# Attention one-hots of eight messages on ScalarE, ties settled one step of the loop sooner, seven output transfers

## Chip, core and metric

The kernel runs on one core of a Trainium2 chip. The metric is the device time of one execution in microseconds, the lower the better. A core has five engines that run side by side and meet at semaphores: TensorE (PE, with its weight loads as PEld), VectorE (DVE), ScalarE (ACT), GpSimd (POOL) and SyncE (SP), which here only issues transfers.

## What is computed

Two graph layers and two feed-forward layers on 3125 nodes of 256 features. The change touches the attention layer's last half and the very end. Cut to these:

```python
# attention over 50000 edges (sorted by dst), 8 heads of 32
logits = einsum('ehd,ehd->eh', q[dst], k[src]) / sqrt(32)
expv = exp(logits - segment_max(logits, dst)[dst])
agg = segment_sum((expv / segment_sum(expv, dst)[dst])[:, :, None] * v[src], dst)
x = x + layernorm(h0 + gelu(agg + h0 @ Wskip + bskip)) * gamma + beta   # h0 = layernorm(x)
# last layer: the nodes with the largest router weights get a feed-forward
weights = z @ wr + br                       # z = layernorm(x)
_, idx = top_k(weights, k)                  # ties: the lower index first
sel_idx = idx[:, :k - 1]
y = (gelu(z @ w1 + b1) @ w2 + b2) * weights
out = x + where(node in sel_idx, y, 0) + z
```

## The kernel before

**Attention.** The edges lie in 416 slots of 128 edges, each slot with targets in one block of 128 nodes. GpSimd gathers keys and values of a slot's sources (`indirect_dma_start`, L1809) into a ring of 38 slots; a gather may overwrite a slot once its message has been made (`msg_set`). The other engines work in 26 steps of 16 slots (`STEPS`, `U`), software-pipelined in an order written out by hand: in pass i of the loop, step i gets its logits, step c = i - 1 its running maximum, weights and first eight messages, and step e = i - 2 its last eight.

- TensorE: `fetch` takes the queries of a pair of slots by a product with transposed one-hots `oht` (L1843) and waits for `oht_set`. `sum_up` (L1864, L1866) adds one slot's messages to its targets: a product of the one-hots `oh` (edge by target, f32) with `msg`. It waits for `oh_ready`, for `msg_set` and for `taken`. L1917 turns the logits of a step, L1907 the maxima `MT` back.
- VectorE (`step`, from L2031): `multiply` (L1988) and `reduce` (L1997) make logits, `message` (L2025) makes messages for two slots out of values and weights, the scans L2039, L2045, L2086 and L2093 carry the maxima along the edges, L2101 subtracts them, `turned_one_hots` (L2006) makes `oht` for the next step, L2111 corrects the running sum and waits until TensorE has done all products of the step before, and `one_hots` (L2012) makes eight of a step's sixteen `oh` at a time: `lane` (0 to 127 along the free axis) compared with `dl`, the edge's target within its block. The front eight (`one_hots(c, 0)`) stand between `multiply(i, 4)` and the scan L2093, the rear eight (`one_hots(c, 1)`) at the end of the step.
- ScalarE: `take` (L1936) copies a finished sum out of PSUM, one for each slot. L1949 picks ends, L1956 and L1967 are the exponentials for the factor and for the weights `wx`, L1961 copies the growth, L1973 the turned logits that L2039 waits for.
- SyncE loads the rows `dlrow` and the breaks `brk` for later steps.

**The end.** TensorE runs the feed-forward in 13 steps of two blocks (`PAIRS`; the last has one block). VectorE meanwhile counts, for each node, the larger weights (L2544), then settles ties: a column `top_col` (L2557) is turned on TensorE (`turn_top`, L2430), reduced, shared out (`share_top`, L2434), and the ties before each node are counted (`count_ties`, L2438, L2439). These three stand around and inside step `TIE_AT` = 11, the twelfth. From L2567 to L2574 follow small operations that give `coef`. Then VectorE adds y times `coef` to X block by block (`add_y`, L2581), each when GpSimd has added the bias to y (`y_ready`, L2521), and SyncE stores block by block (L2508) in a loop that waits for `x_set`; the last block of 53 rows has L2511.

## Time and profile before

| | us |
|---|---|
| median of three timed runs | 2055.31 |
| lowest, highest | 2054.57, 2062.44 |
| profiled run | 2055.77 |
| its span in the trace | 2053.8 |
| attention loop in it, first scan L2039 to the last product | 1166.2 to 1767.7 |
| last phase, to the end of the span | from about 1855 |

Over the whole span TensorE is busy 77%, VectorE 63%, ScalarE 31%, GpSimd 37%. These are means over stages with different limits; in the attention loop VectorE is busy 91% and GpSimd 78% of the time. A span starts at 0 with the program's first instruction, and times of rows are counted from there.

### The profile page before, as it was taken

The numbers are of one execution on the slowest core, as the hardware profiler recorded it, in microseconds if no ns is written. First come the engines' busy times: TensorE is split into PE (matmuls) and PEld (weight loads), VectorE is DVE, ScalarE is ACT, GpSimd is POOL, SyncE is SP. The second block draws the span as 40 slices with busy tenths as digits, with TensorE's granted clock in tenths as the row PEclk, the third lists the DMA queues.
The fourth block names the chain that finished last, engine by engine and source line by source line (L and its number), as shares of the span: only waits on it lengthen the run. The fifth ranks groups of instructions, "written<-read, shape, count | busy, mean of one in ns | idle before, by whom it ended". The sixth has DMA issues, their size and how long they took to land. (4 is left out here: it accounts for less than half of the span.)

```text
span 2053.8 us, 35348 instructions
## 1 busy us (share of the span) xinstructions
...
## 2 busy tenths in 40 slices
...
GB/s 152 39 157 193 122 113 87 49 198 193 222 157 31 97 59 64 64 64 51 102 120 85 212 221 216 207 210 206 219 214 210 208 213 152 119 0 31 4 0 62
DMA packets 117283, 263.04 MB, mean 128 GB/s; under 512 B 23806, under 2 KB 67187, under 8 KB 116731
## 3 DMA queue, kind: packets, MB, share of 16 engines
...
HBM read 198.15 MB, written 63.49 MB: 127 GB/s over the span
## 5 line engine op out<-in xcount | busy, mean ns | idle before, releaser
L1809 POOL DMA_INDIRECT early<-kv_d,src_i x198 | 226.9, 1146 | 167.9 <-POOLq L1733 107.9
L1866 PE MATMUL a_pm<-a_msg,a_oh 128*128 128x264 f32 x832 | 286.9, 459 | 0.1
L1936 ACT ACTIVATE a_total<-a_pm x416 | 162.4, 390 | 363.7 <-PE a_pm L1866 324.6
L1843 PE MATMUL a_pq<-a_Q,a_oht 128*128 x1248 | 202.8, 297 | 43.3 <-DVE a_oht L2006 24.4
L1843 PEld LDWEIGHTS a_pq<-a_Q,a_oht 128*128 128x128 bf16 x1248 | 124.8, 102 | 132.7 <-issue 100.4
L311 PE MATMUL b_pc<-G,X 128*128 128x384 bf16 x925 | 196.4, 326 | 0.0
L582 ACT ACTIVATE X<-b_pb 128x400 bf16<-128x400 f32 x296 | 148.5, 504 | 116.1 <-PE b_pb L922 115.7
L754 DVE TENSOR_TENSOR early<-iota_k,slot_key 128x1600 bf16<-128x1600 bf16 x148 | 146.4, 989 | 55.1 <-PE b_pb L922 54.8
L922 PE MATMUL b_pb<-early,oh_b 128*128 128x200 bf16 x1184 | 155.9, 253 | 16.0 <-DVE early L754 11.1
L1809 POOL DMA_INDIRECT X<-kv_d,src_i x130 | 142.9, 1099 | 39.6 <-issue 39.3
L1866 PEld LDWEIGHTS a_pm<-a_msg,a_oh 128*128 128x128 f32 x832 | 135.1, 204 | 31.7 <-issue 7.3
L1585 DVE TENSOR_TENSOR m_hid<-m_ph,m_b 128x512 f32<-128x512 f32 x56 | 38.7, 692 | 172.1 <-PE m_ph L1514 172.1
L922 PEld LDWEIGHTS b_pb<-early,oh_b 128*128 x1184 | 109.9, 98 | 60.2 <-issue 25.9
L1997 DVE TENSOR_REDUCE a_L<-a_qk 128x16 f32<-128x512 f32 x208 | 139.6, 671 | 2.0
L311 PE MATMUL e_pc<-G3b,c_ring 128*128 128x384 bf16 x825 | 139.5, 326 | 0.0
L1203 POOL MEMSET X<- 128x512 f32 x1 | 0.5, 526 | 353.5 <-PE e_pc L311 353.5
L1864 PE MATMUL a_pm<-a_none,identb 128*128 128x4 bf16 x416 | 72.6, 174 | 54.6 <-issue 29.3
L1809 POOL DMA_INDIRECT late<-kv_d,src_i x88 | 99.1, 1126 | 26.8 <-issue 25.6
...
L311 PEld LDWEIGHTS e_pc<-G3b,c_ring 128*128 128x128 bf16 x825 | 80.8, 98 | 49.5
L1514 PE MATMUL m_ph<-m_w,m_zt 128*128 x224 | 107.0, 601 | 0.1
L1529 PE MATMUL m_py<-m_w,m_ht 128*128 x448 | 106.0, 380 | 0.8 <-ACT m_ht L1566 0.8
...
## 6 DMA issues: line engine op xcount, KB each, us to landing
...
```

Of the source, the lines that this page charges most:

```text
L311: last = nc.tensor.matmul(pc[n % 2][:, 0:PARTS * HID], counts[:, a_, :], G3[:, a_, :], start=(a_ == 0), stop=(a_ == SB - 1))
L582: nc.scalar.activation(c_held[:, j % HELD, :, lo:lo + NPB * W].rearrange("p a (s w) -> p s a w", w=W), pb[n % 4][:, 0:NPB * KEYS].rearrang ...
L754: nc.vector.tensor_tensor(key_ring[:, u % 4, :, :].rearrange("p n (c d) -> p n c d", d=2), iota_k[:, :].rearrange("p (c d) -> p c d", d=2) ...
L922: last = nc.tensor.matmul(pb[n % 4][:, s * KEYS:(s + 1) * KEYS], oh_b[:, h * P:][:, bass.ds(at[k], P)], key_ring[:, u % 4, 2 * k + h, :], ...
L1514: last = nc.tensor.matmul(phid[k][:, :], zt[:, k, c, :], w1[:, bass.ds(at + c * EH, EH)], start=(c == 0), stop=(c == KC - 1))
L1529: last = nc.tensor.matmul(py[k][:, 0:D], ht[:, k, c, :], w2[:, bass.ds(at + c * D, D)], start=(c == 0), stop=(c == HC - 1))
L1809: pool.indirect_dma_start(kvr[g % KV // 2][:, g % 2, :], None, kv_d[:, :], bass.IndirectOffsetOnAxis(ap=src_i[:, g:g + 1], axis=0))\
L1843: done = nc.tensor.matmul(pq[p % PQ][:, k, :], oht[:, i % 2, 2 * j + k, :], q_rows[:, m * D:][:, bass.ds(where[k], D)], start=(k == 0 and ...
L1864: nc.tensor.matmul(pm[:, VW:][:, bass.ds(banks["ahead"][k % 8], 4)], identb[:, :], none[:, 0:4], start=True, stop=False, skip_group_check= ...
L1866: nc.tensor.matmul(pm[:, bass.ds(banks["at"][k % 8], VW)], oh[:, k, :], msg[:, s % MSGS, :], start=False, stop=False, skip_group_check=Tru ...
L1936: nc.scalar.activation(total[:, bass.ds(banks["to"][k % 8], VW)], pm[:, bass.ds(banks["of"][k % 8], VW)], ACT.Copy).then_inc(taken, 1)
L1997: nc.vector.tensor_reduce(L[:, i % 2, 2 * j:2 * j + 2, :], qk[:, p % 2, :, :].rearrange("p k (n d) -> p k n d", d=HD), AX.X, ALU.add)\
```

## The change

`one_hots(c, 0)` is taken out of VectorE's step. ScalarE makes the same eight one-hots: `apart` writes |dl - lane| for one slot (Abs with scale -1 and the slot's `dl` as bias) into `oh`, in four pairs behind takes 9, 10, 12 and 13 of the step before; `one_hots` then turns all eight at once into max(0, 1 - that) (Relu, in place, 128x1024) behind take 14. The rear eight stay on VectorE. The semaphore `oh_ready` is split: `oh_ready` now comes from ScalarE's Relu, `oh_rear` from VectorE; `apart_set` counts the Abs. In the last phase `TIE_AT` becomes 10, and the three tie products stand in the middle of that step's first layer, behind that layer, and between the two blocks of its second layer. SyncE stores blocks 0 to 5, 6 to 11, 12 to 16, 17 to 19, 20 to 21 and 22 to 23 with one transfer each, and the short last block as before. The diff, without the renaming lists:

```diff
@@ -1858,7 +1858,7 @@
                                 banks["ahead"] = load_at(2, s, 8, PE_ONLY, 3 * BANK)
                             if k == 0:
                                 pe.wait_ge(corrected, c + 1)
-                            pe.wait_ge(oh_ready, 2 * c + 1 + k // (U // 2))
+                            pe.wait_ge(oh_ready if k < U // 2 else oh_rear, c + 1)
                             wait_count(pe, taken, s - 1)
                             pe.wait_ge(msg_set, s // 2 + 1)
                             nc.tensor.matmul(pm[:, VW:][:, bass.ds(banks["ahead"][k % 8], 4)], identb[:, :], none[:, 0:4], start=True,
@@ -1936,6 +1936,21 @@
                             nc.scalar.activation(total[:, bass.ds(banks["to"][k % 8], VW)],
                                                  pm[:, bass.ds(banks["of"][k % 8], VW)], ACT.Copy).then_inc(taken, 1)
 
+                    def apart(c, lo, hi):
+                        if not 0 <= c < STEPS:
+                            return
+                        wait_count(act, product, U * (c - 1) + U // 2)
+                        for k in range(lo, hi):
+                            nc.scalar.activation(oh[:, k, :], lane[:, :], ACT.Abs, scale=-1.0,
+                                                 bias=dl[:, U * c + k:U * c + k + 1]).then_inc(apart_set, 1)
+
+                    def one_hots(c):
+                        if not 0 <= c < STEPS:
+                            return
+                        act.wait_ge(apart_set, U // 2 * (c + 1))
+                        part = oh[:, 0:U // 2, :]
+                        nc.scalar.activation(part, part, ACT.Relu, scale=-1.0, bias=ones[:, 0:1]).then_inc(oh_ready, 1)
+
                     act.wait_ge(blank_set, 1)
                     act.wait_ge(cleared, 9)
                     for i in range(STEPS + 2):
@@ -1948,19 +1963,26 @@
                             for n, at in enumerate((0, P - 1)):
                                 nc.scalar.activation(ends[:, n, :], of_slot[:, :], ACT.Copy, scale=MT[:, at:at + 1])\
                                     .then_inc(ends_set, 1)
-                        take(e, 9, 11)
+                        take(e, 9, 10)
+                        apart(c, 0, 2)
+                        take(e, 10, 11)
+                        apart(c, 2, 4)
                         take(e, 11, 12)
                         if on:
                             act.wait_ge(grown_set, c + 1)
                             wait_count(act, at_first_set, c)
                             nc.scalar.activation(factor[:, :], grown[:, :], ACT.Exp, scale=SCALE).then_inc(factor_set, 1)
                         take(e, 12, 13)
+                        apart(c, 4, 6)
                         if on:
                             act.wait_ge(factors, c + 1)
                             wait_count(act, corrected, c)
                             nc.scalar.activation(grow[:, :], p_grow, ACT.Copy).then_inc(grow_set, 1)
                         take(e, 13, 14)
-                        take(e, 14, 16)
+                        apart(c, 6, 8)
+                        take(e, 14, 15)
+                        one_hots(c)
+                        take(e, 15, 16)
                         if on:
                             act.wait_ge(less_set, c + 1)
                             wait_count(act, msg_set, PR * c)
@@ -2006,12 +2028,12 @@
                         nc.vector.tensor_scalar(oht[:, i % 2, :, :], dlrow[:, :, :], number[:, 0:1], None, ALU.is_equal)\
                             .then_inc(oht_set, 1)
 
-                    def one_hots(c, half):
-                        wait_count(dve, product, U * (c - 1) + U // 2 * (half + 1))
-                        at = slice(U // 2 * half, U // 2 * (half + 1))
+                    def one_hots(c):
+                        wait_count(dve, product, U * c)
+                        at = slice(U // 2, U)
                         nc.vector.tensor_tensor(oh[:, at, :], lane[:, :].unsqueeze(1).broadcast_to([P, U // 2, P]),
-                                                dl[:, U * c + U // 2 * half:U * c + U // 2 * (half + 1)].unsqueeze(2)
-                                                .broadcast_to([P, U // 2, P]), ALU.is_equal).then_inc(oh_ready, 1)
+                                                dl[:, U * c + U // 2:U * c + U].unsqueeze(2).broadcast_to([P, U // 2, P]),
+                                                ALU.is_equal).then_inc(oh_rear, 1)
 
                     def message(c, lo, hi):
                         if not 0 <= c < STEPS:
@@ -2087,8 +2109,6 @@
                                 .then_inc(start_chain, 1)
                         multiply(i, 4)
                         if on:
-                            one_hots(c, 0)
-                        if on:
                             dve.wait_ge(start_chain, 3 * c + 3)
                             nc.vector.tensor_tensor_scan(MT[:, ::-1], brk[:, half, P:0:-1], MT[:, ::-1], starts[:, 1:2], ALU.add,
                                                          ALU.max).then_inc(mt_set, 1)
@@ -2119,7 +2139,7 @@
                         reduce(i, 7)
                         message(c, 6, 8)
                         if on:
-                            one_hots(c, 1)
+                            one_hots(c)
 
                     nc.vector.memset(none[:, :], 0.0).then_inc(cleared, 1)
                     nc.vector.memset(share8[:, :], 1.0 / HEADS).then_inc(cleared, 1)
@@ -2380,7 +2400,7 @@
                      "tie_step", "tie_back", "y_ready", "w_sum"))
                 block = ph2.enter_context(nc.Block())
                 LAST = FULL + 1 - 2 * (PAIRS - 1)
-                TIE_AT = PAIRS - 2
+                TIE_AT = PAIRS - 3
                 WOVEN = 2
 
                 def woven(n):
@@ -2404,7 +2424,7 @@
                             pe.wait_ge(zt_set, 2 * n + 2)
                         for h in range(FC):
                             if ties and h == FC // 2:
-                                share_top()
+                                turn_top()
                             wait_count(pe, h_gelu, FC * n + h - 3)
                             for c in range(KC):
                                 last = nc.tensor.matmul(ps_h[h % 4][:, 0:blocks * P], r_w1[:, c, h * P:(h + 1) * P],
@@ -2414,8 +2434,10 @@
                             if weave:
                                 turn(woven(n) + h + 2)
                         if ties:
-                            count_ties()
+                            share_top()
                         for m in range(blocks):
+                            if ties and m:
+                                count_ties()
                             wait_count(pe, y_copied, 2 * n + m - 1)
                             for h in range(FC):
                                 pe.wait_ge(h_gelu, FC * n + h + 1)
@@ -2449,8 +2471,8 @@
                         step(n)
 
                     pe.wait_ge(wt_set, 1)
-                    turn_top()
                     step(TIE_AT, ties=True)
+                    step(PAIRS - 2)
                     step(PAIRS - 1, LAST)
 
                 @block.scalar
@@ -2503,13 +2525,13 @@
                     sp.wait_ge(w_out, 16)
                     sp.dma_start(every[:, :], w_d.rearrange("(o b) p -> o (b p)", o=1).broadcast_to([P, NODES]))\
                         .then_inc(every_in, 16)
-                    with sp.Fori(0, FULL) as b:
-                        sp.wait_ge(x_set, b + 1)
-                        sp.dma_start(out[bass.ds(b * P, P), :], X[:, bass.ds(b, 1), :].rearrange("p o f -> p (o f)"))\
-                            .then_inc(x_out, 16)
+                    ends = [0, 6, 12, 17, 20, 22, FULL]
+                    for lo, hi in zip(ends, ends[1:]):
+                        sp.wait_ge(x_set, hi)
+                        sp.dma_start(rows(out[0:FULL * P, :], hi)[:, lo:hi, :], X[:, lo:hi, :]).then_inc(x_out, 16)
                     sp.wait_ge(x_set, FULL + 1)
                     sp.dma_start(out[FULL * P:N, :], X[0:TAIL, FULL, :]).then_inc(x_out, 16)
-                    sp.wait_ge(x_out, 16 * (FULL + 1))
+                    sp.wait_ge(x_out, 16 * len(ends))
 
                 @block.gpsimd
                 def _(pool):
```

Order of VectorE in a middle step, from the scan L2086 on (L2108 after), a_qk being multiply and a_msg message. Before:

```order
L2086 SCALAR_TENSOR_TENSOR a_MT<-a_brk,a_starts,a_MT 128x128
L1988 TENSOR_TENSOR a_qk<-a_pq,X 128x512
L2012 TENSOR_TENSOR a_oh<-lane,dl 128x1024
L2093 SCALAR_TENSOR_TENSOR a_MT<-a_brk,a_starts,a_MT 128x128
L1997 TENSOR_REDUCE a_L<-a_qk 128x16
L2025 TENSOR_TENSOR a_msg<-early,a_wx 128x528
L1988 TENSOR_TENSOR a_qk<-a_pq,X 128x512
L2101 TENSOR_TENSOR a_less<-a_L,a_pb 128x128
```

After (lines 22 further down):

```order
L2108 SCALAR_TENSOR_TENSOR a_MT<-a_brk,a_starts,a_MT 128x128
L2010 TENSOR_TENSOR a_qk<-a_pq,early 128x512
L2113 SCALAR_TENSOR_TENSOR a_MT<-a_brk,a_starts,a_MT 128x128
L2019 TENSOR_REDUCE a_L<-a_qk 128x16
L2047 TENSOR_TENSOR a_msg<-late,a_wx 128x528
L2010 TENSOR_TENSOR a_qk<-a_pq,early 128x512
L2121 TENSOR_TENSOR a_less<-a_L,a_pb 128x128
```

What moved: a_oh is gone from between multiply and the next scan, and all that follows stands one place nearer.

Order of ScalarE in a middle step, from take 12 (its register write is the ISA row ahead of it, not shown) to the weights' exponential (a_total is a take, a_grow the growth). Before:

```order
L1936 ACTIVATE a_total<-a_pm 128x264
L1961 ACTIVATE a_grow<-a_pb 128x8
L1936 ISA
L1936 ACTIVATE a_total<-a_pm 128x264
L1936 ISA
L1936 ACTIVATE a_total<-a_pm 128x264
L1936 ISA
L1936 ACTIVATE a_total<-a_pm 128x264
L1967 ACTIVATE a_wx<-a_less 128x128
```

After:

```order
L1936 ACTIVATE a_total<-a_pm 128x264
L1944 ACTIVATE a_oh<-lane,dl 128x128 x2
L1980 ACTIVATE a_grow<-a_pb 128x8
L1936 ISA
L1936 ACTIVATE a_total<-a_pm 128x264
L1944 ACTIVATE a_oh<-lane,dl 128x128 x2
L1936 ISA
L1936 ACTIVATE a_total<-a_pm 128x264
L1952 ACTIVATE a_oh<-a_oh,ones 128x1024
L1936 ISA
L1936 ACTIVATE a_total<-a_pm 128x264
L1989 ACTIVATE a_wx<-a_less 128x128
```

What moved: four of the Abs and the Relu now stand ahead of takes 13, 14 and 15 and of a_wx; four more stand behind takes 9 and 10.

Order of TensorE at the end, behind the loop over feed-forward steps (r_pt is written by the three tie products). Before:

```order
L2430 MATMUL r_pt<-ident,r_top_col 1x128
L2410 MATMUL r_ps_h<-r_zt_all,late 128x256 x8
L2434 MATMUL r_pt<-r_top_one,ones 128x1
L2410 MATMUL r_ps_h<-r_zt_all,late 128x256 x8
L2438 MATMUL r_pt<-r_last_of,before 128x26
L2439 MATMUL r_pt<-r_last_of,ones 128x26
L2422 MATMUL r_ps_y<-late,r_ht 128x256 x16
L2410 MATMUL r_ps_h<-r_zt_all,late 128x128 x16
L2422 MATMUL r_ps_y<-late,r_ht 128x256 x8
```

After:

```order
L2430 MATMUL r_ps_h<-r_zt_all,late 128x256 x8
L2452 MATMUL r_pt<-ident,r_top_col 1x128
L2430 MATMUL r_ps_h<-r_zt_all,late 128x256 x8
L2456 MATMUL r_pt<-r_top_one,ones 128x1
L2444 MATMUL r_ps_y<-late,r_ht 128x256 x8
L2460 MATMUL r_pt<-r_last_of,before 128x26
L2461 MATMUL r_pt<-r_last_of,ones 128x26
L2444 MATMUL r_ps_y<-late,r_ht 128x256 x8
L2430 MATMUL r_ps_h<-r_zt_all,late 128x256 x16
L2444 MATMUL r_ps_y<-late,r_ht 128x256 x16
L2430 MATMUL r_ps_h<-r_zt_all,late 128x128 x16
L2444 MATMUL r_ps_y<-late,r_ht 128x256 x8
```

What moved: the tie products stand in step 10, which is unrolled now as steps 11 and 12 are, and step 11 has none.

## Rows read from the trace of the kernel before

How to read them. Windows: the stretch and its length, then busy time (and instructions) of PE, PEld, DVE, ACT and POOL, the granted clock, the DMA engines' busy share and GB/s. Timeline: start, duration, engine, line, operation, output<-inputs, how many; in brackets the engine's idle time before it and what ended that. Waits: who waited <- for whom, us in total, times, longest. Groups: line, operation, shapes, how many | busy us, mean ns | idle before. A line's summary: duration in ns (least/median/most), then first and last start.

**Rows 1.** Two neighbouring steps, then the 24 steady ones: windows, busy time by engine.

```profile
1513.83:1537.22 23.39, 19.91 (x110) 13.33 (x109) 21.01 (x43) 7.14 (x23) 18.57 (x16) 0.93 0.74 210
1537.22:1559.60 22.38, 18.77 (x110) 12.35 (x109) 20.99 (x42) 7.19 (x23) 17.72 (x16) 1.00 0.73 208
1188.87:1741.11 552.24, 468.08 (x2580) 308.12 (x2578) 503.04 (x1007) 172.50 (x529) 429.86 (x378) 0.96 0.73 208
```

**Rows 2.** VectorE's timeline in the step 1513.83 to 1537.22.

```profile
1523.43 1.20 DVE L2012 TENSOR_TENSOR a_oh<-lane,dl 128x1024 f32<-128x1024 f32 x1
1524.56 0.47 DVE L2093 TENSOR_TENSOR_SCAN a_MT<-a_brk,a_starts,a_MT 128x128 f32<-128x128 f32 x1
...
1527.54 0.73 DVE L2006 TENSOR_SCALAR a_oht<-a_dlrow,number 128x2048 bf16<-128x2048 bf16 x1
1528.34 0.44 DVE L2111 TENSOR_TENSOR a_pm<-a_pm,a_grow 128x264 f32 x1
1528.69 0.74 DVE L2025 TENSOR_TENSOR a_msg<-early,a_wx 128x528 f32<-128x528 f32 x1
...
1537.22 0.42 DVE L2039 TENSOR_TENSOR_SCAN a_MT<-a_brk,a_LT 128x128 f32<-128x128 f32 x1 [1.68 <-ACT a_LT L1973]
```

**Rows 3.** TensorE's timeline in the same step, around its end.

```profile
1527.44 0.69 PE L1866 MATMUL a_pm<-a_msg,a_oh 128*128 128x264 f32 x2
1529.00 0.92 PE L1843 MATMUL a_pq<-a_Q,a_oht 128*128 x6 [0.86 <-DVE a_oht L2006]
1531.27 0.18 PE L1864 MATMUL a_pm<-a_none,identb 128*128 128x4 bf16 x1 [1.35 <-issue]
```

**Rows 4.** Waits from 1200 to 1740 us: total, times, longest.

```profile
PE a_pq L1843 <- DVE a_oht L2006: 19.1, 23, 0.9
...
PEld a_pb L1907 <- DVE a_MT L2093: 3.7, 17, 0.4
```

**Rows 5.** ScalarE's timeline in the same step.

```profile
1524.32 0.39 ACT L1936 ACTIVATE a_total<-a_pm  x1
...
1527.72 0.39 ACT L1936 ACTIVATE a_total<-a_pm  x1 [1.75 <-PE a_pm L1866]
1528.00 0.30 ACT L1967 ACTIVATE a_wx<-a_less 128x128 f32<-128x128 f32 x1
```

**Rows 6.** ScalarE's groups of instructions, the forms nearest to the new ones.

```profile
L1213 ACT ACTIVATE early<-early,dinv 128x128 f32<-128x128 f32 x25 | 7.8, 387 | 13.6 <-DVE early L1249 13.6
...
L259 ACT ACTIVATE G3b<-early 128x640 bf16<-128x640 f32 x5 | 3.7, 736 | 0.2
```

**Rows 7.** GpSimd's gathers: the line's summary, and one in the timeline.

```profile
L1809 POOL DMA_INDIRECT early<-kv_d,src_i x198: 942/949/2333, 1138.2 to 1705.3; - x198
L1809 POOL DMA_INDIRECT X<-kv_d,src_i x130: 942/949/2268, 1171.5 to 1732.7; - x130
...
1523.21 2.25 POOL L1809 DMA_INDIRECT early<-kv_d,src_i  x1 [0.30 <-issue]
```

**Rows 8.** All engines' timeline of the last 60 us, then SyncE's last wait.

```profile
1996.06 0.18 DVE L2557 TENSOR_REDUCE r_top_col<-r_coef 128x1 f32<-128x26 f32 x1
...
2003.51 7.07 PE L2410 MATMUL r_ps_h<-r_zt_all,late 128*128 x32
...
2025.43 0.19 DVE L2567 COPY r_tie_count<-r_pt 128x26 f32<-128x26 f32 x1 [3.57 <-PE r_pt L2439]
...
2027.43 14.62 DVE L2581 SCALAR_TENSOR_TENSOR X<-r_y,r_coef,X  x25 [0.47 <-DVE r_coef L2574]
2028.13 21.09 SPq L2508 DMA_DIRECT2D out_x<-X  x24
...
2039.95 0.63 POOL L2521 TENSOR_TENSOR r_y<-r_y,late 128x256 f32<-128x256 f32 x1 [6.14 <-ACT r_y L2485]
2049.44 0.28 SPq L2511 DMA_DIRECT2D out_x<-X  x1
...
SPq L2353 <- DMA out_x<-X: 3.7, 1, 3.7
```

4 lines of the change are left out of this document (2 added, 2 removed).

## The prediction

> **What bounds the kernel now.** The page first: the span is 2053.8 us in a run of 2055.8 (the median of the three timed runs is 2055.3). Two stretches are touched: the attention loop, and the last 30 us. I read each in the timeline, engine by engine, and then its waits.
>
> *Attention.* The loop makes 26 steps. [rows 1] holds two neighbouring steps and the 24 steady ones together: 552.24 / 24 = 23.0 us a step, in which VectorE is busy 21.0 and TensorE 18.8 to 19.9. One step takes 22.38 us with the granted clock at 1.00, the one ahead of it 23.39 at 0.93; VectorE does the same work in both, so the difference is TensorE's, and TensorE's order of work, not VectorE's load alone, sets the step. [rows 2] and [rows 3] show where the two engines meet. VectorE ends the turned one-hots (L2006) at 1528.27; TensorE, whose last product of the step ended at 1528.13, starts the first fetch only at 1529.00, 0.86 us idle with L2006 named. 1.35 us of "issue" follow before the next product (it loads 16 registers there). Further on VectorE waits itself: 1.68 us ahead of L2039, for ScalarE's copy of a transpose that TensorE makes late. So the loop runs: VectorE from L2039 to L2006 without a pause worth the name, then TensorE from the fetch to the transpose, then VectorE again. [rows 4] counts it over the steady stretch: 19.1 us in 23 waits on L2006 (0.83 each) and 3.7 us in 17 on L2093 (0.16 a step over 23).
>
> *A second runner.* GpSimd's 416 gathers run from 1138.2 to 1732.7 with medians of 949 and 0.30 us between them [rows 7], 1.25 us each, and yet take 594.5 / 415 = 1.43 us on average, 22.9 us for 16. That is the step's own length: the gathers are as near to being the bound as the arithmetic.
>
> *The end.* In [rows 8] the column of tie candidates is ready at 1996.06, but its first transpose stands ahead of the twelfth step, so the coefficients come at about 2027 and the 25 additions start at 2027.43. SyncE issues its 24 transfers of 128 KB over 21.09 us (0.90 us each) and the last, short one at 2049.44, while the additions ended at 2042.05 (2027.43 + 14.62). SyncE's loop ends last.
>
> **Part 1, the front one-hots leave VectorE.** Removed: one L2012 per step, 1.20 us, of which 1.13 is pitch (1523.43 to 1524.56, where L2093 starts right behind it). It lies inside the stretch from L2039 to L2006, so L2006 would end 1.13 us earlier, at 1527.14. TensorE can't use it all. Its own last product ends at 1528.13 and no fetch can pass it; I leave 0.1 us for the handover, so of 0.83 us about 0.73 goes; with the 0.16 at L2093, 0.89 us a step. What is late next is TensorE itself, and L2111, which waits for that same last product: it stood at 1528.34 and stays 0.2 us behind 1528.13. VectorE then idles about 1 us there, which costs nothing while the fetch no longer waits. 25 steps have such a fetch: 25 x 0.89 = 22 us. If TensorE could follow entirely, VectorE's 26 x 1.13 = 29 us would be the ceiling.
>
> **Part 2, what ScalarE takes on.** Per step eight ACTIVATE of 128x128 with a bias column and one of 128x1024. The trace has no such Abs; the nearest rows are L1213 (128x128 with one column as operand, 0.387 us) and, at the cheap end, the exponential of 128x128 at 0.30 [rows 5, 6]. For the wide one I go on from 128x640 at 0.736 [rows 6] with 0.87 ns an element, the slope between that row and the 0.30 at 128: 1.07 us, and at proportion as the upper end 1.18. Per step 8 x 0.387 + 1.07 = 4.2 us, on an engine with 7.1 of 23.4 us busy [rows 1]. Pairs lie in gaps: the tightest place is from the copy at 1524.32 (ends 1524.71) to the one at 1527.72 [rows 5]. It must now hold two Abs, the one copy that stood in it, and the Relu: 0.77 + 0.39 + 1.07, and 0.4 that I allow for waits on its own semaphores, = 2.6 of 3.0 us. So the copy at 1527.72 and the exponential at 1528.00 keep their place, by 0.4 us. Queued behind the Relu are just these two, and behind them VectorE's message (L2025 at 1528.69), behind that the product of 1531.27. That product would move to about 1530.5 and the message ends at 1529.43: another 1.1 us of cover. The front one-hots themselves are ready near 1527.4, three microseconds ahead of their product. Cost taken: nothing; bounds 0 and, with every term at its upper end (Abs 0.62, twice the exponential's), 0.2 us late, under the cover. A gain can't come from it.
>
> The Trainium skill (ScalarE: Activation LUTs, What ACT_TABLE_LOAD costs) gives 280 ns + 0.833 ns an element with a pointer bias; by it, as an estimate, the Relu takes 1.13 us and the tight place has 0.3 us left instead of 0.4.
>
> **Part 3, clock.** Steps at 1.00 and 0.93 differ by 1.01 us; the 24 steps average 23.01 against 22.38 at full clock, so 15 us in all is lost to the lower level. What comes ahead of the slow stretch in the step of 23.39 is the pair of idles, 0.86 and 1.35 us. With the first gone the share may shrink: between 0 and 15 us. It can't show in full, because of the next part.
>
> **Part 4, gathers.** A gather beside a front one-hot is long: 2.25 us at 1523.21, where L2012 starts at 1523.43 [rows 2, 7]. Without it, it would be 0.95, 1.30 us less; where a one-hot falls between two gathers it costs them nothing. The gathers' whole excess over 1.25 us is 594.5 - 415 x 1.25 = 76 us, 2.9 a step, for two one-hots and all else; I give the front one 1.0 of it, 26 us in all, between 0 and 34. The gathers would then need 21.9 us for 16 and end near 1706. With 22.9 against steps of 23.0 they build up no lead now, so the attention phase can't gain much more than they do. I take 22 from TensorE and 3 of the clock's 15: **25 us**, just under that ceiling.
>
> One page speaks against the change's full worth. The Trainium skill says (SBUF — State Buffer, Who interferes with whom) that a tensor_tensor with both inputs in SBUF holds back only GpSimd work that reads SBUF, and infers that descriptor generation isn't held. Taken so, no gather shortens, and the first rival holds. The trace sides with its first half, not with the inference: the 2.25 us gather lies beside L2012, which has two SBUF inputs.
>
> **Part 5, ties in the eleventh step.** The transpose of the top column goes to the middle of the step that starts at 2003.5 [rows 8], at 2007.0, 11 us after its input; the share at 2010.5; the count between the two halves of the second layer, 2014.0. From count to first addition is 2.0 us now (2025.43 to 2027.43), so additions begin at 2016.5, 10.9 us earlier. At 14.6 / 25 = 0.6 us they are through block 21 at 2030, and then wait for y: block 24 is added behind GpSimd's row at 2039.95 (ends 2040.58), so until 2041.2. The same four small products move from one step to the one ahead; nothing is gained or lost by that. Alone, this part wins nothing, since SyncE would still need 21 us from its start; that start is what moves.
>
> **Part 6, seven transfers.** The big ones need additions 5, 11, 16, 19, 21 and 23, which end at 2020, 2024, 2027, 2029, 2030 and 2034.5. The last short one follows the last addition by 0.2 us: 2041.4 instead of 2049.44, **8.0 us**. From its issue to the end of the span is 4.4 us now (3.7 of it the wait for landing, [rows 8]). I keep these. Could the bytes be late? 3.2 MB over 20 us is 160 GB/s from 2020; the loop now moves 128 KB per 0.90 us, 145 GB/s. If 145 were the ceiling, the end would slip by 1 to 2 us: gain 6 to 8.
>
> **Sum.** 2055.8 - 25 - 8.0 = 2022.8 against the profiled run, 0.5 less against the median: 2022.
>
> **Rivals.**
> 1. *The gathers keep their pace*: something else than L2012 makes them long. Speaks for it: 16 of them take as long as a step now; against it: the long gather beside L2012. Attention gains what lead they have, which I put at 1 us at most, the end 8: 2046.3. Chance 0.06. (The inference in the Trainium skill's SBUF — State Buffer, Who interferes with whom, would lead here.)
> 2. *ScalarE or VectorE's new wait eats a part*: a copy late by more than its cover in every step, or TensorE dropping to the lower level more often (1.0 us a step, up to 12 more steps). Attention gains 2 to 12 us: 2035 to 2045. Chance 0.08.
> 3. *ScalarE becomes the loop's bound, slower than before.* Place: the stretch 1524.7 to 1527.7. With x us too much there, the message ends at 1529.43 + x, and part 1 is gone once that passes today's product at 1531.27: x = 1.84. The 8 us of the end are eaten as well from x = 2.15 (26 x 0.31), and since two Abs lie in the place with 0.4 us to spare, that is an Abs of 0.39 + 2.55 / 2 = 1.66 us. At 1.9 us each x is 2.6: 26 x 0.78 - 8 = 12 us slower, 2067. A reload of tables for each change from Exp to Abs would do it; the order of instructions has none inside the loop, and no other row comes near such a price. Chance 0.02.
> 4. *All of the clock comes back and gathers save 1.3 each*: 29 us or more from attention, 2018 and down to 2010. Below 2014: 0.03.
>
> The forecast, 2014 to 2035, has 0.81. The range is that case's: its ends are VectorE's ceiling plus a little (29 + 8 = 37, and 4 for what of the clock or of the gathers comes on top) and an attention gain of 13 with the end's lower bound. A measurement of this kernel tells about 0.5% (10 us) from no change, so 2045 and below is faster: 0.81 + 0.08 + 0.03 = 0.92; rival 1 is within: 0.06; rival 3: 0.02.
>
> **What would show it.** Right: L2039's pitch near 22.0; the wait of the fetch on L2006's successor near 0.1 us; VectorE idle 1 us ahead of the correction; exactly one gather over 1.9 us per step instead of two, the last starting near 1706; the additions starting 10.9 us earlier than now against the start of their phase, SyncE's last issue within 0.3 us of the last addition. Wrong: a pitch of 22.9 with VectorE waiting on gathers (rival 1); ScalarE's copies starting straight behind Abs or Relu with TensorE waiting on them (rivals 2 and 3); an Abs above 0.6 us; a last transfer issued late.

## The result, and the profile after

The changed kernel takes 2010.06 us (median of four runs, 2008.39 to 2014.22) against 2056.54 (four runs of before, 2054.57 to 2062.44): a ratio of 0.9772 with a 95% interval of 0.9747 to 0.9798. It is faster, as forecast, but by 46 us where 33 were forecast; the time lies 4 us below the lower end of the range, 2014.

The profiled run took 2010.08 us, its span is 2008.4, 45.4 less than before. The first scan of the loop comes 1.8 us later, its first step is 0.4 shorter; the rest is in three places, and the first one holds the surprise. Windows of the changed kernel, columns as in [rows 1]: two steps at full clock and the next with some of it lost, the 24 steady steps, and the drain from the last scan L2061 (the old L2039) to the last product.

```profile
1556.53:1577.89 21.36, 18.89 (x112) 12.56 (x110) 19.84 (x41) 10.77 (x32) 16.79 (x16) 1.00 0.77 214
1577.89:1599.04 21.15, 18.64 (x108) 12.30 (x107) 19.81 (x43) 10.26 (x32) 16.28 (x17) 1.00 0.79 232
1599.04:1621.50 22.46, 20.14 (x110) 13.36 (x109) 19.82 (x43) 10.49 (x32) 17.27 (x18) 0.92 0.78 228
1190.24:1707.81 517.57, 458.84 (x2579) 304.57 (x2578) 474.13 (x983) 252.68 (x745) 387.34 (x377) 0.97 0.77 221
1707.81:1729.65 21.84, 18.31 (x90) 11.54 (x88) 12.37 (x28) 14.61 (x42) 0.00 (x0) 1.00 0.00 1
```

| part of the span, us | before | after | difference |
|---|---|---|---|
| up to the first scan, and the first step | 1188.87 | 1190.24 | +1.4 |
| 24 steady steps | 552.24 | 517.57 | -34.7 |
| drain: last scan to last product | 26.6 | 21.8 | -4.8 |
| last product to SyncE's last issue | 281.7 | 274.4 | -7.3 |
| that issue to the end of the span | 4.4 | 4.4 | 0 |

A step now takes 21.57 us on average, not 23.01. There are two kinds of step: those whose products of `sum_up` all run at full clock (0.7 us a pair), and those in which some pairs take 1.2 us. The former went from 22.39 us (11 of 24) to 21.23 (16 of 24), the latter from 23.53 to 22.25. So 24 x 1.16 = 27.8 us come from the order of the work, and what lies above full clock fell from 552.24 - 24 x 22.39 = 14.9 us to 517.57 - 24 x 21.23 = 8.1, 6.8 us more.

The handover between VectorE and TensorE, which the forecast rested on, in the step that begins at 1577.89. TensorE's timeline of the changed kernel, answering to [rows 3]:

```profile
1589.13 0.38 PE L1907 MATMUL a_pb<-ident,a_MT 128*128 128x128 f32 x2
1589.46 0.91 PE L1843 MATMUL a_pq<-a_Q,a_oht 128*128 x6
...
1591.04 0.69 PE L1866 MATMUL a_pm<-a_msg,a_oh 128*128 128x264 f32 x2
1591.88 0.94 PE L1843 MATMUL a_pq<-a_Q,a_oht 128*128 x6
1594.18 0.17 PE L1864 MATMUL a_pm<-a_none,identb 128*128 128x4 bf16 x1 [1.36 <-issue]
...
1615.67 1.20 PE L1866 MATMUL a_pm<-a_msg,a_oh 128*128 128x264 f32 x2
```

The fetch at 1591.88 has no idle bracket: the 0.86 us of waiting for the turned one-hots is gone. The 1.36 us of issue before the next product is not. The last row, from the next step, is the first pair of products behind such an idle at the lower level: 1.20 us, not 0.69. VectorE's timeline at the same place, answering to [rows 2]:

```profile
1590.42 0.73 DVE L2028 TENSOR_SCALAR a_oht<-a_dlrow,number 128x2048 bf16<-128x2048 bf16 x1
1591.94 0.44 DVE L2131 TENSOR_TENSOR a_pm<-a_pm,a_grow 128x264 f32 x1 [0.79 <-PE a_pm L1866]
```

VectorE is now early, and waits 0.79 us ahead of the correction for TensorE's last product. ScalarE's timeline there, answering to [rows 5]:

```profile
1589.43 0.39 ACT L1936 ACTIVATE a_total<-a_pm  x1 [0.29 <-PE a_pm L1866]
1589.72 1.14 ACT L1952 ACTIVATE a_oh<-a_oh,ones 128x1024 f32<-128x1024 f32 x1
1591.32 0.39 ACT L1936 ACTIVATE a_total<-a_pm  x1 [0.46 <-PE a_pm L1866]
1591.60 0.30 ACT L1989 ACTIVATE a_wx<-a_less 128x128 f32<-128x128 f32 x1
```

The take behind the Relu still waits for TensorE, so nothing was late. ScalarE's two new groups over the 24 steps, columns as in [rows 6]:

```profile
L1944 ACT ACTIVATE a_oh<-lane,dl 128x128 f32<-128x128 f32 x192 | 65.5, 392 | 0.0
L1952 ACT ACTIVATE a_oh<-a_oh,ones 128x1024 f32<-128x1024 f32 x24 | 27.4, 1141 | 0.0
```

Waits from 1200 to 1700 us, answering to [rows 4], in which L2028 (the turned one-hots) no longer appears:

```profile
DVE a_pm L2131 <- PE a_pm L1866: 19.9, 23, 1.2
...
POOL early L1809 <- DVE a_msg L2047: 5.7, 17, 0.8
```

The gathers' summary, answering to [rows 7]:

```profile
L1809 POOL DMA_INDIRECT early<-kv_d,src_i x198: 942/949/2011, 1139.8 to 1668.4; - x198
L1809 POOL DMA_INDIRECT X<-kv_d,src_i x130: 942/949/2008, 1173.0 to 1693.2; - x130
```

VectorE waits for no landed gather in that stretch (2.2 us in 4 waits in the profile of before), and GpSimd waits for messages to free the ring: the gathers are ahead, not behind. Their 416 issues take 553.4 us, 1.33 each, where the forecast allowed them 1.37 and they had 1.43. The end, answering to [rows 8]:

```profile
1958.86 0.18 DVE L2579 TENSOR_REDUCE r_top_col<-r_coef 128x1 f32<-128x26 f32 x1
...
1977.97 0.18 DVE L2589 COPY r_tie_count<-r_pt 128x26 f32<-128x26 f32 x1 [3.58 <-PE r_pt L2461]
...
1980.43 13.64 DVE L2603 SCALAR_TENSOR_TENSOR X<-r_y,r_coef,X  x23 [0.46 <-DVE r_coef L2596]
1983.96 13.66 SPq L2531 DMA_DIRECT2D out_x<-X  x6
...
2003.53 0.48 DVE L2603 SCALAR_TENSOR_TENSOR X<-r_y,r_coef,X 128x256 f32<-128x256 f32 x1 [6.32 <-POOL r_y L2543]
2004.05 0.26 SPq L2533 DMA_DIRECT2D out_x<-X  x1
```

The last issue stands 0.04 us behind the end of the last addition, which waited 6.32 us for y.

### The profile page after: what moved, and what is told of

Same layout as the page of the kernel before. It is cut to its first block and busy times, and to the rows that moved or that the text cites. A ratio compares the mean times of both kernels' runs of the same rounds, so it can differ in the third digit from the quotient of the medians.

```text
span 2008.4 us, 35401 instructions
## 1 busy us (share of the span) xinstructions
PE 1574.5 (78%) x8997; PEld 1136.5 (57%) x8998; DVE 1273.0 (63%) x2670; ACT 731.7 (36%) x1821; POOL 711.3 (35%) x798
## 5 line engine op out<-in xcount | busy, mean ns | idle before, releaser
L1866 PE MATMUL a_pm<-a_msg,a_oh 128*128 128x264 f32 x832 | 276.1, 445 | 0.2
L1809 POOL DMA_INDIRECT early<-kv_d,src_i x198 | 201.9, 1020 | 168.3 <-POOLq L1733 107.8
L1843 PE MATMUL a_pq<-a_Q,a_oht 128*128 x1248 | 198.6, 292 | 20.7 <-DVE a_oht L2028 6.0
L1809 POOL DMA_INDIRECT X<-kv_d,src_i x130 | 135.0, 1038 | 40.6 <-issue 35.4
L1866 PEld LDWEIGHTS a_pm<-a_msg,a_oh 128*128 128x128 f32 x832 | 130.3, 197 | 30.4 <-issue 3.7
L311 PEld LDWEIGHTS b_pc<-G,X 128*128 128x128 bf16 x925 | 87.2, 98 | 23.3
```

Source lines behind the costliest of these rows:

```text
L311: last = nc.tensor.matmul(pc[n % 2][:, 0:PARTS * HID], counts[:, a_, :], G3[:, a_, :], start=(a_ == 0), stop=(a_ == SB - 1))
L1809: pool.indirect_dma_start(kvr[g % KV // 2][:, g % 2, :], None, kv_d[:, :], bass.IndirectOffsetOnAxis(ap=src_i[:, g:g + 1], axis=0))\
L1843: done = nc.tensor.matmul(pq[p % PQ][:, k, :], oht[:, i % 2, 2 * j + k, :], q_rows[:, m * D:][:, bass.ds(where[k], D)], start=(k == 0 and ...
L1866: nc.tensor.matmul(pm[:, bass.ds(banks["at"][k % 8], VW)], oh[:, k, :], msg[:, s % MSGS, :], start=False, stop=False, skip_group_check=Tru ...
```

## Experiments

In every case the number is the median of four to ten runs, and the ratio is against runs of before on the same chip. Steps and drains are read from one profile each. Two theories run through the expectations. Theory 1: TensorE's chain sets the step, through where VectorE's work stands in it. Theory 2: VectorE's load, or the pace of the gathers, sets it.

### Which part brought what

The attention part alone, each half of the end alone, and both halves. In the first, `TIE_AT` and the order of the three tie products, and SyncE's loop over 24 blocks, are as before; the other three are the kernel before with (cut)

```diff
-                TIE_AT = PAIRS - 2
+                TIE_AT = PAIRS - 3
...
-                    with sp.Fori(0, FULL) as b:
-                        sp.wait_ge(x_set, b + 1)
...
+                    ends = [0, 6, 12, 17, 20, 22, FULL]
+                    for lo, hi in zip(ends, ends[1:]):
```

the first hunk (with its tie products), the second, or both.

> The changed kernel with the end of before: ties settled in the twelfth step, 24 transfers. It isolates the attention loop. The two traces put 34.7 us of the difference into the 24 steady steps, 0.4 into the first, 4.75 into the drain behind the last scan and 7.3 into the end; so if the parts add up, this kernel takes 2056.5 - 38 = 2018 us (0.981). If the 46 us came partly from the two ends helping each other (an earlier start of the output meeting other transfers, say), it would lie above 2022 or below 2014. The forecast on record gave the attention loop 25 us: 2031. The pitch of a step at full clock should be 21.2 us as in the changed kernel, and the last additions again be followed by SyncE's late loop, some 7.4 us before the last issue.

> Before with the ties in the eleventh step and the seven transfers; the attention loop is that of before. The forecast's working says -8.0 us (the last issue 0.2 us behind the last addition instead of 8 behind it), with bounds of 6 and 8; the changed kernel's trace says -7.3 from the last product of attention to the last issue. So 2048.5 to 2049.5. A rival: if the drain's 4.75 us belongs to the end (less output still in flight, another clock behind the loop), this kernel takes about 2044. The loop should stay at 22.4 us a step at full clock.

> Before with only the seven transfers in place of 24. The additions still start where they do now (2027.43 in the trace of before) and end at 2042.05; seven issues then follow the additions directly and the last goes out about 0.3 us behind the last addition, near 2042.3 instead of 2049.44: -7 us if the transfers' bytes keep up, 2049.5. Its rival: the bytes are the bound. Then 3.2 MB in 15 us (213 GB/s against 145 in the loop of before) would not land in time; at 145 GB/s the last would land about 22 us behind the first addition, where it lands now, and nothing is won. The forecast's working (part 5) says the two parts together give 8.0; if this one gives 7 alone, the ties' move is worth 1 us or less.

> Before with only the ties settled in the eleventh step. Additions start some 10.9 us earlier (at about 2016.5 of before's time). SyncE's loop needs 21.1 us for its 24 issues: from 2017.3 it would be through at 2038.4, but blocks 22 to 24 come with y at 2034.5 and 2040.6, so the last issue would follow the last addition at about 2041.5: -8 us as well. The forecast's text says that alone this part wins nothing since SyncE still needs 21 us from its start; read strictly by that sentence, it gives 0, read by its next half sentence (the start is what moves), up to 8. Near 2048.5 the two parts are substitutes for each other; near 2056.5 only the transfers count; in between, the loop of issues is slowed by what else runs in the eleventh and twelfth step.

| kernel | us | ratio, 95% interval | 24 steps | last product to span's end |
|---|---|---|---|---|
| before, same chip | 2058.7 | | 552.2 | 286.1 |
| attention alone | 2017.6 | 0.9799 (0.9768 to 0.9829) | 516.1 | 288.0 |
| both ends alone | 2050.8 | 0.9965 (0.9941 to 0.9990) | 559.2 | 279.3 |
| transfers alone | 2047.2 | 0.9954 (0.9932 to 0.9976) | 551.3 | 280.7 |
| ties alone | 2049.0 | 0.9952 (0.9931 to 0.9973) | 550.6 | 279.7 |
| changed | 2010.1 | 0.9772 (0.9747 to 0.9798) | 517.6 | 278.7 |

By the ratios attention brings 2.0% or 41 us (35 to 48) and the end 0.35% or 7 us (2 to 12): they add up, and the excess over the forecast is all in attention. In the last column, one profile each but free of the loop's scatter, either half of the end alone wins nearly what both win. VectorE's and SyncE's timeline with the transfers alone, then with the ties alone:

```profile
2027.13 14.63 DVE L2581 SCALAR_TENSOR_TENSOR X<-r_y,r_coef,X  x25 [0.47 <-DVE r_coef L2574]
2030.65 11.11 SPq L2509 DMA_DIRECT2D out_x<-X  x6
2041.81 0.35 SPq L2511 DMA_DIRECT2D out_x<-X  x1
```

```profile
2015.02 21.09 SPq L2510 DMA_DIRECT2D out_x<-X  x24
2037.41 0.48 DVE L2583 SCALAR_TENSOR_TENSOR X<-r_y,r_coef,X 128x256 f32<-128x256 f32 x1 [6.32 <-POOL r_y L2523]
2037.92 0.28 SPq L2513 DMA_DIRECT2D out_x<-X  x1
```

With the ties alone, the 24 issues end at 2036.11 and the last block's y comes after that: the slow loop is hidden. The two halves are substitutes, and behind both stands GpSimd's last y.

### VectorE's time, or its second input?

What was removed had two properties: 1.2 us of VectorE ahead of the turned one-hots, and two SBUF inputs beside the gathers. Four kernels take them apart. Into the changed kernel goes, at the place of the old one-hots, either a sum (one SBUF input) or a comparison (two) of 1024 elements with an unused result. The comparison has two waits more, which guard the buffer it writes and aren't shown:

```diff
                        if on:
+                            nc.vector.tensor_reduce(spare[:, :], lane[:, :].unsqueeze(1).broadcast_to([P, U // 2, P]), AX.X, ALU.add)
```

```diff
+                            nc.vector.tensor_tensor(qk[:, 1, :, :].rearrange("p k d -> p (k d)").bitcast(BF16)
+                                                    .rearrange("p (n d) -> p n d", d=P),
+                                                    lane[:, :].unsqueeze(1).broadcast_to([P, U // 2, P]),
+                                                    dl[:, U * c:U * c + U // 2].unsqueeze(2).broadcast_to([P, U // 2, P]),
+                                                    ALU.is_equal).then_inc(spared, 1)
```

Or one of them stands behind the turned one-hots of the next step: the front one-hots themselves (the kernel before with both ends, and one call moved), and the sum.

```diff
-                            one_hots(c, 0)
...
                        turned_one_hots(i + 1)
+                        if on:
+                            one_hots(c, 0)
```

> The changed kernel with a VectorE instruction put back where the front one-hots stood: a sum over 1024 elements read from one 128x128 table (one SBUF input, result unused), of about the same length as the removed one (1.2 us). Theory 1 (TensorE waits for VectorE's chain, so VectorE's time alone counts): all of the attention's gain in a step goes again, about 1.1 us x 25 = 28 us plus what the clock loses with the idle at the fetch: 2038 to 2048. Theory 2 (the gathers were the bound, and a one-hot with two SBUF inputs beside them holds them back): an instruction with one input costs the gathers nothing, so the loop stays near 21.3 us a step: 2010 to 2018. If the clock alone is what comes and goes, steps at full clock keep 21.23 and only their number changes.

> As the kernel with the sum, but the instruction put back is a comparison of two SBUF inputs over 1024 elements, as the removed one was, its result (16-bit, unused) into the buffer of products that is free there. Theory 1: as the sum, 2038 to 2048, apart from a difference in the two instructions' lengths times 25. Theory 2: the gathers beside it are long again (2.0 to 2.3 us instead of 0.95) and it costs 25 us or more over the kernel with the sum. So the difference between the two kernels, freed of the difference of their lengths, is the price of what VectorE's second input does to GpSimd's gathers: 0 by theory 1, 15 us or more by theory 2.

> Before with both parts of the end, and the front one-hots still on VectorE, but one place later: behind the turned one-hots of the next step (which TensorE's fetch waits for) and ahead of the correction. VectorE's work and the gathers' disturbance are those of before; only the place on VectorE's queue differs. Theory 1 (TensorE's chain is the bound; what counts is what stands ahead of the turned one-hots): VectorE would idle 0.8 to 1.1 us there in the changed kernel, so most of the gain is had by this alone: of 38 us of attention some 20 to 30, 2018 to 2028. Against it within theory 1: the correction and the message behind it come 1.1 us later, and where these are late for the product of 1531.27, some of it goes: 2025 to 2035. Theory 2 (VectorE's load or its disturbance of the gathers is the bound): attention stays as before, 2049.

> The changed kernel with the sum of 1024 elements (one SBUF input, 1.1 to 1.2 us of VectorE, result unused) behind the turned one-hots of the next step and ahead of the correction, the place that the front one-hots have in the kernel where they only moved. It separates the two things that may have kept that kernel at 2036. If it was VectorE's load and the lateness of what stands behind (correction and messages): the same here, steps of 22 to 22.7 us, 2030 to 2036. If it was the hold of a two-input instruction on the gathers (VectorE waited 28 us for landed gathers there between 1190 and 1690, and 0 in the changed kernel): a one-input sum leaves the gathers alone, steps stay at 21.2 to 21.6 us apart from 0.3 for what VectorE's 0.8 to 1 us of idle time there doesn't cover, and the kernel takes 2010 to 2020.

| us (24 steps) | one SBUF input | two SBUF inputs |
|---|---|---|
| ahead of the turned one-hots | 2045.9 (553.7) | 2050.7 (555.9) |
| behind them | 2013.4 (519.5) | 2035.8 (545.9) |
| neither (changed) | 2010.1 (517.6) | |

The four ratios are 0.9950 (0.9926 to 0.9975), 0.9958 (0.9938 to 0.9977), 0.9794 (0.9770 to 0.9819) and, for the one at the lower right, 0.9888 (0.9865 to 0.9911). First the hold. GpSimd's and VectorE's timeline with the comparison, then with the sum, both ahead:

```profile
1199.02 2.20 POOL L1810 DMA_INDIRECT early<-kv_d,src_i  x1 [0.30 <-issue]
1199.18 1.20 DVE L2116 TENSOR_TENSOR a_qk<-lane,dl 128x1024 bf16<-128x1024 f32 x1
```

```profile
1198.49 0.95 POOL L1810 DMA_INDIRECT early<-kv_d,src_i  x1 [0.30 <-issue]
1198.75 1.20 DVE L2113 TENSOR_REDUCE a_spare<-lane 128x8 f32<-128x1024 f32 x1
```

Same length, same place; between 1190 and 1700 a gather of 1.5 us or more meets the comparison in 13 of 22 steps and the sum in none of 22. In the other 9 steps the longest gather beside the comparison takes 1.35 to 1.43 us.

The comparison also writes 1024 elements where the sum writes 8. That isn't what holds: `multiply` (L1988) writes 512 f32 elements and has its second input in PSUM, and in the profile of before the 42 gathers that lie beside nothing but such multiplications, reductions and one operation on 8 elements take 0.95 us, every one. So VectorE's second SBUF input does hold a gather. The Trainium skill (SBUF — State Buffer, Who interferes with whom) says that an instruction with at most one SBUF input, outside the modes that use both ports, stays out of GpSimd's way and one with two holds GpSimd's reads: this agrees. Its inference that descriptor generation isn't held by the latter doesn't hold for these indirect gathers.

How long a hold is depends on where the gather starts. The rear one-hots with the gather beside them, in the kernel before and in the changed one:

```profile
1557.14 1.21 DVE L2012 TENSOR_TENSOR a_oh<-lane,dl 128x1024 f32<-128x1024 f32 x1
1557.17 2.00 POOL L1809 DMA_INDIRECT X<-kv_d,src_i  x1 [0.30 <-issue]
```

```profile
1597.28 1.21 DVE L2034 TENSOR_TENSOR a_oh<-lane,dl 128x1024 f32<-128x1024 f32 x1
1597.87 1.45 POOL L1809 DMA_INDIRECT early<-kv_d,src_i  x1 [0.30 <-issue]
```

Whether it starts 0.03 us behind the one-hots or 0.59, the gather ends 2.03 to 2.04 us behind their start, some 0.83 behind their end. Between 1190 and 1700, 21 of 22 rear one-hots of before have a gather of 2.0 us beside them; in the changed kernel 4 of 23 do, and the other 19 one of 1.44. The same instruction thus costs GpSimd 1.05 us in one kernel and mostly 0.5 in the other.

But the hold decides next to nothing in the upper row (2 to 5 us, and the two intervals overlap), since there the step is lost with the sum already. TensorE's timeline with the sum ahead, then its waits from 1200 to 1700:

```profile
1481.18 0.92 PE L1844 MATMUL a_pq<-a_Q,a_oht 128*128 x6 [0.31 <-issue]
1484.30 0.91 PE L1844 MATMUL a_pq<-a_Q,a_oht 128*128 x6 [0.87 <-DVE a_oht L2029]
```

```profile
PE a_pq L1844 <- DVE a_oht L2029: 18.4, 22, 0.9
```

The fetch's wait is back, 0.84 us a step as in [rows 4], and with it 0.31 us of issue ahead of the fetch before, which the changed kernel lacks (1589.46). The gathers meanwhile run 11 us ahead of their use. In the lower row it decides nearly everything: 22 us. With the one-hots merely moved, VectorE waits for gathers (same stretch):

```profile
DVE a_qk L1988 <- DMA early<-kv_d,src_i: 13.9, 21, 1.4
...
DVE a_qk L1988 <- DMA X<-kv_d,src_i: 8.3, 13, 1.5
...
DVE a_qk L1988 <- DMA late<-kv_d,src_i: 7.5, 10, 1.7
```

29.7 us in 500, where the sum at the same place has 6.6; TensorE in turn waits 39.5 us for messages, against 15.9. The two kernels of this row differ in one thing more, that the moved ones are the one-hots in use and ScalarE makes none; what ScalarE does is priced below, at nothing.

So before there were two bounds at nearly the same 23 us, of which TensorE's chain was the one that ended last: VectorE hardly waited for a gather. The kernel with both ends alone, 2050.8, is the one to compare with. Taking away one bound alone brings 15 us (moved, 2035.8, with the pitch at full clock at 22.37 as before) or 5 (sum ahead, 2045.9, not clear of noise); taking away both, 37 (sum behind) or 41. "Moved" lies at the upper end of what the first theory expected or above it, and the difference between the comparison and the sum, for which the second wanted 15 us or more, is 5: neither theory alone has the table. VectorE's 1.2 us themselves cost 2 to 3 us, not clear of noise, once they stand where it would idle.

### What ScalarE's and VectorE's remaining one-hots cost

> The changed kernel with ScalarE's eight Abs and one Relu done only for the first step: left out are those of the 25 later steps, so the output is not the reference's. It prices what ScalarE took on. The forecast took its cost as nothing (bounds 0 and 0.2 us late under a cover of 1.1): 2008 to 2012. If the nine instructions delay copies that TensorE waits for, up to 0.5 us a step: 1998. The two rows that would show it are the copy behind the Relu (1591.32, which waits 0.46 us for TensorE) and the exponential at 1591.60.

> The changed kernel with the rear one-hots made only for the first step: left out is their making in the 25 later steps (the products then use the first step's, so the output is not the reference's). It takes another 1.13 us of VectorE and its hold on one gather out of each step, as the change did with the front ones. Theory 1 (what counts is whose chain ends last): in the changed kernel the scan that opens a step (1599.04) starts right behind ScalarE's copy of the transposed scores (1598.73 to 1599.01), which TensorE's transpose sets; VectorE without the rear one-hots only waits there for 1.1 us. So nearly nothing is won in the 24 steps, 0 to 5 us: 2005 to 2012. Theory 2 (VectorE's load or the gathers' pace is the bound, the reason the forecast gave for its 25 us): 1.1 us a step again, 25 us: about 1985.

The kernel takes 2010.5 us (ratio 0.9772, 0.9738 to 0.9805) without ScalarE's: its 93 us of new work cost nothing that can be measured. It takes 2009.0 (0.9753, 0.9728 to 0.9777) without the rear ones on VectorE, 24 steps in 515.4 us. That is the first theory's number, against 1985 by the second: VectorE's load is no bound in the changed kernel. Its waits for the turned scores, from 1200 to 1680, rise by 20 us in exchange:

```profile
DVE a_MT L2062 <- ACT a_LT L1995: 26.8, 22, 2.4
```

against 6.9 us in 7 waits there in the changed kernel.

### What bounds it now

TensorE's 16 register loads for a step's first eight sums, issued ahead of the fetch (cut):

```diff
+                    def preload(c, k):
+                        if 0 <= c < STEPS:
+                            banks["at"] = load_at(1, U * c + k, 8, PE_ONLY, 3 * BANK)
+                            banks["ahead"] = load_at(2, U * c + k, 8, PE_ONLY, 3 * BANK)
...
+                        preload(c, 0)
                        fetch(i + 1, 0)
```

Then the same without the rear one-hots, and with these on ScalarE as well (Abs behind takes 0, 2 and 3, Relu behind take 5). Two more change the gathers' lead alone: the ring cut from 38 slots to 34 in the changed kernel, and, with the loads ahead, VectorE's first product waiting for six landed gathers.

```diff
-        KV = 38
+        KV = 34
```

```diff
-                        for g in (2 * p, 2 * p + 1):
+                        for g in (2 * p, 2 * p + 1) if p else range(6):
```

> The changed kernel with TensorE's 16 register loads (1.35 us of issue between the first fetch of a step and the first product) moved ahead of that fetch, where TensorE waits for nothing else now. If the loads cost their 1.35 us wherever they stand, nothing changes: 2010. If some of it can lie beside the matmuls that are still running from the last product (they are issued ahead of being executed), the step shortens by up to that: up to 0.5 us a step, 12 us, 1998; the limit then is VectorE, which would idle 0.79 us less at the correction. If theory 1 is right that TensorE's chain is the bound at 21.2 us with VectorE idle 0.8 us a step, a gain must be possible here; under theory 2 the gathers (1.25 us each, 20.0 for 16) still leave 1.2 us a step too.

> The register loads ahead of the fetch and the rear one-hots made for the first step only (left out in the 25 later ones, the output is not the reference's). With the loads ahead of the fetch alone, steps took 21.76 us on average and VectorE waited 28 us for landed gathers between 1200 and 1700, which the changed kernel doesn't (0): TensorE's chain was shorter, and the gathers (1.36 us each, lead 3 us) became the bound. Here one hold on the gathers and 1.13 us of VectorE are gone as well. If the gathers were what kept the moved loads from paying, steps now fall to 20.2 to 20.6 us, and the kernel takes 1985 to 1995; if the loads cost their 1.35 us in any place, it takes what the kernel without rear one-hots alone takes, within 3 us.

> A candidate: the register loads ahead of the fetch, and the rear one-hots on ScalarE too (eight more Abs, in the 2 us gap behind the step's first take and behind the next takes, and one more Relu behind the copy of the scores and two takes), nothing left out. ScalarE then has about 14.6 us a step. If ScalarE's additions stay off the chain, it takes what the kernel with the loads ahead and no rear one-hots takes: 1985 to 1995, by theory 1. The tight place is the Relu: it would end about 1.1 us behind the take of the sixth product, at 1601.0 on the changed kernel's clock, with the ninth product at 1601.3 there and about 1 us earlier here. So up to 0.9 us a step may be lost again: 2005.

> The changed kernel with room for 34 gathers in place of 38, nothing else. In the changed kernel the gathers run ahead until the ring is full: they lead their use by 3.6 us at first, by 10 from the twelfth step on. With four gathers' room less the lead can't pass about 4.7 us, that of before. If the lead only follows from slack (the steps of 21.2 us are TensorE's, the gathers could do with less), the time stays at 2008 to 2013. If the large lead is what lets the gathers pass between VectorE's one-hots (few are held there in the changed kernel, 4 over 1.9 us in 24 steps, against 6 and 13 held ones in the kernel with the loads moved, at a lead of 5), the steps go to 21.8 us and the kernel to about 2020.

> The kernel with TensorE's register loads ahead of the fetch, whose first product on VectorE also waits until six gathers have landed in place of two: the loop starts some 5 us later, and the gathers lead by 9 us from the start. With the loads ahead alone the gathers stayed at a lead of 5 us, went at 1.364 us each and made the step 21.76 us. If the pace of the gathers depends on where their holds fall, and a larger lead is a better place that holds itself: steps of 21.0 to 21.3, 24 x 0.6 - 5 = 9 us less than with the loads alone: about 2001. If the gathers' pace is 1.36 us whatever the lead, the lead is eaten in ten steps and the kernel ends where the one with the loads alone does (2010) or up to 2 us above.

Lead is the time from the end of a pair's second gather to the start of the multiplication that uses it, read at the first pair of a step; pace is the mean distance of gathers' starts from 1190 to 1700.

| kernel | us | ratio, 95% interval | 24 steps | gathers' pace x 16 | lead |
|---|---|---|---|---|---|
| before | 2056.5 to 2057.6 | | 552.2 | 23.1 | 4 to 8 |
| changed | 2010.1 | 0.9772 (0.9747 to 0.9798) | 517.6 | 21.4 | 3.6, then 10 |
| ring of 34 | 2015.9 | 0.9800 (0.9784 to 0.9816) | 523.6 | 21.8 | 4 to 6 |
| loads ahead | 2010.4 | 0.9759 (0.9726 to 0.9792) | 522.3 | 21.8 | 4 to 6 |
| loads ahead, late start | 2013.0 | 0.9762 (0.9721 to 0.9803) | 522.7 | 21.9 | 10.3, then 4 to 6 |
| loads ahead, no rear | 2004.8 | 0.9738 (0.9712 to 0.9763) | 509.1 | 21.1 | 4 to 6 |
| loads ahead, rear on ScalarE | 2006.8 | 0.9753 (0.9728 to 0.9778) | 509.1 | 21.2 | 4 to 5 |

First what the loads cost at their new place. TensorE's timeline with the loads ahead:

```profile
1593.62 0.69 PE L1870 MATMUL a_pm<-a_msg,a_oh 128*128 128x264 f32 x2
1595.53 0.94 PE L1843 MATMUL a_pq<-a_Q,a_oht 128*128 x6 [1.22 <-issue]
1596.53 0.17 PE L1868 MATMUL a_pm<-a_none,identb 128*128 128x4 bf16 x1
```

The idle has moved with them. Over the steps at full clock TensorE sits idle 1.26 us ahead of the fetch and 0.08 behind it, where the changed kernel has 0.09 and 1.38: both together are 0.13 us a step shorter, 3 us in the loop. So the loads cost nearly their whole time wherever they stand, the case in which nothing was to be won.

What does change is that VectorE, which waits for no gather in the changed kernel, now does:

```profile
DVE a_qk L2015 <- DMA early<-kv_d,src_i: 12.8, 19, 1.7
...
DVE a_qk L2015 <- DMA X<-kv_d,src_i: 8.5, 13, 1.6
```

It waits 28.1 us in all. Why the gathers have no lead there (4 to 6) when the changed kernel, with a TensorE chain that is nearly as long, has 10 is not shown. The late start was to test this and doesn't: its head start of 10.3 us was used up by VectorE in the light first pass, ahead of the first scan (5.7 at the second pass), so no steady step ran with a long lead, and its four runs scatter from 1997.6 to 2019.2.

Without the rear one-hots, and the loads ahead, the gathers go at 1.32 us each, VectorE waits only 7.1 us for them, and the step takes 21.2 us: not the 20.2 to 20.6 expected, and the kernel 2004.8 where 1985 to 1995 was. VectorE idles 0.87 us ahead of the correction for TensorE's last product, and TensorE has its 1.23 us of issue ahead of the fetch. TensorE's chain, the loads in it, sets the step.

So two bounds lie close again, TensorE's chain at 21.2 and the gathers at 21.1 to 21.9, and the candidate with nothing left out, 2006.8, can't be told from the changed kernel: the intervals overlap. Its profile has a drain of 28.39 us, 6.5 more than the changed kernel's, at a granted clock of 0.76:

```profile
1696.44:1724.83 28.39, 23.84 (x89) 14.86 (x88) 11.51 (x27) 18.81 (x52) 0.00 (x0) 0.76 0.00 1
```

The drain's length goes with the clock in it (21.84 at 1.00, 22.65 at 0.92, 26.6 at 0.81), whichever kernel: 21.85 with the one-hots moved, 22.9 with the ties alone. Four profiles with before's loop have drains of 22.9 to 26.6 us, three with the changed loop 21.8 to 23.6, so how much of the 4.8 us in the table at the top is one execution's luck stays open. The clock within the loop is no luck: profiles with before's loop have 12 to 16 steps of 24 with products at the lower level (before, both ends, transfers, ties), those with the changed loop 5 to 8 (changed, attention alone, without ScalarE's one-hots).

## Why the prediction was wrong, and where it was right

- *The wait at the fetch (part 1): right.* Over the steps at full clock TensorE's idle ahead of that fetch fell from 0.83 us to 0.09, by 0.74, forecast 0.73; VectorE idles 0.87 us on average ahead of the correction, forecast 1. The sum ahead confirms from the other side that L2006 sets the fetch: 1.2 us of VectorE work at that place, whether sum or comparison, costs 36 to 41 us.
- *The 0.16 at L2093: mis-sized.* From the last product ahead of the transpose L1907 to the fetch behind it, the time fell from 0.56 us to 0.21, by 0.35: behind that wait stood 0.30 us of issue ahead of the fetch, where the code has two register loads, and it is 0.01 now. With 0.74 that is 1.09 of the 1.16 a step; 24 steps give 27.8 us instead of the 22 of the text.
- *ScalarE (part 2): right.* Abs 392 ns (387 forecast), Relu 1.14 us (1.07; the Trainium skill's estimate of 1.13, under ScalarE: Activation LUTs, What ACT_TABLE_LOAD costs, was nearer). Cost nil, by experiment.
- *Clock (part 3): mis-sized.* The bounds of 0 to 15 were right, and 6.8 in the steps came back, where 3 was taken, since part 4 seemed to leave room for no more.
- *Gathers (part 4): the step that failed.* The text gave the front one-hots 1.0 us a step of the gathers' excess, 26 us in all and 34 at most. So the gathers "would then need 21.9 us for 16" and the attention phase "can't gain much more than they do", and the sum stopped at 25. Measured, the 416 gathers take 553.4 us instead of 594.4: 41.0 less, beyond the upper bound, and attention alone gains 41 (35 to 48). Its mechanism stands: a comparison with two SBUF inputs holds a gather 1.3 us, and the gathers would have been a bound of about 23 us, since VectorE waits for them as soon as the one-hots leave TensorE's path but stay on VectorE. The price was wrong. A hold is no fixed cost of the instruction beside the gather that can be shared out (2.9 a step, 1.0 for the front one-hots); it is what is left of that instruction when the gather starts. With the front one-hots gone the gathers fell otherwise against the rear ones too, and these now cost them 0.5 us in 19 of 23 steps, not 1.05. The profile of before has 36 gathers over 1.9 us between 1190 and 1700, the changed one 4 and not the one a step that was forecast. In its first twelve steps, before the ring was full, 16 gathers took 20.9 us, and their lead grew from 3.6 to 10 us; afterwards they followed at 21.4. What sets where they fall stays open. A long lead alone doesn't do it: with the sum ahead the lead is 11 us and all 22 rear one-hots have a gather of 2.0 us beside them. The ring of 34 (8 over 1.9, steps of 21.8) can't decide it either, as 2015.9 and 2010.1 have overlapping intervals, and its expectation took before's lead for 4.7 us, where the trace has up to 8.
- *Ties (part 5): direction right, one sentence wrong.* Additions start 9.0 us earlier counted from the last product, forecast 10.9. "Alone, this part wins nothing" was wrong: 6.4 us in the last column, since SyncE's 21 us are then over before the last y.
- *Transfers (part 6): right.* 7.3 us in the two profiles, forecast 8.0 with 6 to 8 as bounds. Over all profiles, last product to the span's end takes 277.8 to 279.9 us in those with both halves and 286.1 and 288.0 in the two with the old end.
- *The rivals.* The gathers did not keep their pace (1), ScalarE ate nothing (2, 3). The fourth, "all of the clock comes back and gathers save 1.3 each", lay nearest, with a chance of 0.03: it allowed down to 2010. Less than it asked for was enough: half of the clock came back.

The same sum with what was measured: 24 x 1.16 + 6.8 + 7.3 = 41.9 us, where the forecast had 22 + 3 + 8.0 = 33. The drain's 4.8 on top and the later first scan's 1.4 off give the profile's 45.4 but for rounding. The drain's part was in no term of the forecast and may be luck; the other 9 us were the mis-sized terms.
